# Differential attention between two feed-forwards: two slots in a turn, the first normalisation moved behind the weighing by V

## The chip, the cores and the metric

One Trainium2 chip, eight cores. Each core computes one of the eight sequences and holds all weights; nothing is exchanged between cores. The metric is the device time of the slowest core, in microseconds.

## The reference, cut

x has 512 rows of 128 numbers for each core. All arithmetic is float32.

```python
x = x + 0.5 * ffn(layernorm(x))
x = x + attention(layernorm(x))
x = x + 0.5 * ffn(layernorm(x))

def ffn(z):                                   # 8 experts, all used, 128 -> 512 -> 128
    return sum((silu(z @ Wg[e]) * (z @ Wu[e])) @ Wd[e] for e in range(8))

def attention(z):                             # 16 heads, D = 64
    Q = einsum('bse,hec->bhsc', z, Wq) + bq   # 128 columns a head: Q1 and Q2; K the same
    K = einsum('bse,hec->bhsc', z, Wk) + bk
    V = einsum('bse,hed->bhsd', z, Wv) + bv
    P = softmax(Q1 @ K1.T / 8) - lam * softmax(Q2 @ K2.T / 8)
    Y = concat_heads(P @ V) @ Wo + bo
    return 0.2 * (layernorm(Y) * gamma + beta)
```

## The kernel before, in words

Every product of the projections and of the scores is made of three: each operand is split into a high part that the fast float32 form of the matrix engine takes exactly, and a low part, the rest; high by high, low by high and high by low are summed in PSUM (`three_pass`). The transposes of the probabilities and the weighing by V are plain float32.

The program has three stages in a row: feed-forward, attention, feed-forward. The change lies in the attention. Its unit is the slot: one head and one tile of 128 query rows, 64 slots (16 heads by 4 tiles). For a slot i

- TensorE computes two score tiles of 128 by 512 (`score`, six matmuls on half the rows each) into `psA[i % 2]`, one bank for each softmax;
- VectorE takes the two negated row maxima (`maximum`);
- ScalarE makes the two exponentials `e1` and `e2` with the row sums (`exps`);
- VectorE takes the reciprocals of the two sums, 1/s1 and 1/s2 (`reciprocals`);
- the mixture e1/s1 - lam e2/s2 is formed in `e1`: GpSimd scales e1, scales e2 and adds; in some slots VectorE scales e2, in each fourth one it does the last step itself (`mix`);
- TensorE transposes it in four blocks into `psT` (`transpose_p`), ScalarE copies that to `probs_kq` (`copy_p`).

Heads go in pairs. When the eight slots of a pair are copied, `weigh_v` multiplies by V into `psO` in four steps, two slots apart; ScalarE and VectorE form the high and low part of the result, with bv added (`high_o`, `low_o`), and `project_o` adds the product by Wo into `psY`. All this is spread over the slots by fixed lags: `MIX`, `TURN`, `COPY`, `WEIGH`, `O_HIGH`, `O_LOW`, `O_PROJECT`. The q and k of the head after next, and in the first sixteen slots V, are filled into `psM` in between (`M_AT`, `fill_m`, `high_m`, `low_m`, `copy_v`).

Each engine has its own list of instructions, written out in this order, and runs it in order; it waits only on semaphores. VectorE for instance does in step i the maxima of slot i, then the reciprocals of slot i-1, then a mixing, a low part, a copy:

```python
for i in range(DVE_STEPS):
    if i < SLOTS:
        maximum(i)
    if (past := slot_due(i, MIX)) is not None:
        reciprocals(past)
```

The last pair is weighed and projected in two halves of 256 rows, since the layer norm of Y and of the next stage wait for it. Weights of the second feed-forward are loaded during the attention by SP's queue (`load_use`, a ring of two), and those of its first two experts are split into high and low parts there (`split_low` on GpSimd at the steps `LAST_SPLIT` and `LATE_STEP`, the casts on VectorE).

Of the kernel before, what the change touches and what calls it, by code (L numbers as in the profile page):

```python
# [66 lines left out]
def program(nc, m, ctx, X, Wq, bq, Wk, bk, Wv, bv, Wo, bo, gamma, beta, lam, Wg, Wu, Wd, out):  # L67
# [18 lines left out]
    E1, E2 = 5, 4  # L86
# [30 lines left out]
    neg_max, sums, recips = m.sb("neg_max", [P, E1, 2]), m.sb("sums", [P, E1, 2]), m.sb("recips", [P, E1, 2])  # L117
# [8 lines left out]
    o_hi, o_lo = m.sb("o_hi", [P, S], F32R), m.sb("o_lo", [P, S], F32R)  # L126
# [10 lines left out]
    psH = [psM[:, 0:HS], psO[:, 0:HS]]  # L137
# [19 lines left out]
    e1_scaled, e2_dve, e2_pool, probs_dve, probs_pool = (  # L157
        m.sem(n) for n in ("e1_scaled", "e2_dve", "e2_pool", "probs_dve", "probs_pool"))
# [59 lines left out]
    M_AT = {2 * n + 1: ("v", n) for n in range(2 * J)}  # L218
    for h in range(H - 2):
        early = {H - 4: (0, 1), H - 3: (-1, 0)}.get(h, (0, 2))  # L220
        M_AT[h * QT + early[0]] = ("k", h + 2)
        M_AT[h * QT + early[1]] = ("q", h + 2)
    M_ORDER = FIRST + [M_AT[i] for i in sorted(M_AT)]
    M_HEADS = [use for use in M_ORDER if use[0] != "v"]

# [32 lines left out]
    TURNED_LAST, COPIED_LAST = SLOTS + 1, SLOTS + 2  # L258
    HALF_AT = (COPIED_LAST, COPIED_LAST + 1)
    LAST_O_HIGH, LAST_PROJECT, LAST_Y, LAST_TURN = 1, 2, 3, 3  # L260
    SPARE_T = SLOTS - HALF_SLOTS
    ATTN_STEPS = HALF_AT[1] + LAST_TURN + 1
    DVE_STEPS = COPIED_LAST + 1
    LATE_U = NE + 1
    LATE_STEP = {20: 0, 24: 1, 28: 2}
    LAST_SPLIT = 10

    def slot_due(i, lag):
        return i - lag if 0 <= i - lag < SLOTS else None

    def turned_at(i):

        return [s for s in range(SLOTS) if min(s + TURN, TURNED_LAST) == i]

    def copied_at(i):

        return [s for s in range(SLOTS) if min(s + COPY, COPIED_LAST) == i]

    def pair_due(i, lags):
        for g in range(LAST):  # L280
            if i == 2 * QT * g + lags[g == LAST - 1]:
# [10 lines left out]
    def half_due(i, lag):  # L292
        return HALF_AT.index(i - lag) if i - lag in HALF_AT else None

    SCALED_V, SCALED_LESS, MIXED_V = (0, 2), (2,), (3,)
    COPIED_V = (SLOTS - 3, SLOTS - 1)

    def scaled_by_vector(i):  # L300
        return i == SLOTS - 1 or i % QT in SCALED_V and i % (2 * QT) not in SCALED_LESS

    def copied_by_vector(i):
        return i in COPIED_V

    def mixed_by_vector(i):
        return i % QT in MIXED_V

    def count(which, i):

        return sum(s % QT in which for s in range(i + 1))

    def pool_mixed(i):
        return i + 1 - count(MIXED_V, i)

    def e2_scaled(i):

        by_vector = sum(scaled_by_vector(s) for s in range(i + 1))
        return (e2_dve, by_vector) if scaled_by_vector(i) else (e2_pool, i + 1 - by_vector)

    def mixed(i):

        return (probs_dve, count(MIXED_V, i)) if mixed_by_vector(i) else (probs_pool, pool_mixed(i))
# [5 lines left out]
    def _(sp):  # L329
# [44 lines left out]
        for u in range(2, NE + RING):  # L374
            load_use(u)
            for n in (2 * u - 4, 2 * u - 3):
                if n < len(A_PIECES):
                    load_piece(n)
            if u == 3:
                load_biases()  # L380
        for u in range(NE + RING, PASSES * NE):
            load_use(u)
# [7 lines left out]
    def _(pool):  # L390
# [28 lines left out]
        def mix(i):  # L419

            r1, r2 = recips[:, i % E1, 0:1], recips[:, i % E1, 1:2]
            pool.wait_ge(recip_done, i + 1)
            if not mixed_by_vector(i):
                nc.gpsimd.tensor_scalar(e1[:, i % E1], e1[:, i % E1], r1, 1.0, ALU.mult, ALU.mult).then_inc(e1_scaled, 1)  # L424
            if not scaled_by_vector(i):
                nc.gpsimd.tensor_scalar(e2[:, i % E2], e2[:, i % E2], r2, minus_lam[:], ALU.mult, ALU.mult).then_inc(e2_pool, 1)  # L426
            if not mixed_by_vector(i):
                pool.wait_ge(e1_scaled, pool_mixed(i))
                pool.wait_ge(*e2_scaled(i))
                nc.gpsimd.tensor_tensor(e1[:, i % E1], e1[:, i % E1], e2[:, i % E2], ALU.add).then_inc(probs_pool, 1)  # L430
# [14 lines left out]
        for i in range(SLOTS + MIX):  # L445
            if (past := slot_due(i, MIX)) is not None:
                mix(past)
            if i == LAST_SPLIT:
                split_low(NE, 2)
            if i in LATE_STEP:  # L450
                split_low(LATE_U, LATE_STEP[i])
# [6 lines left out]
    def _(dve):  # L458
# [83 lines left out]
        def copy_v(use):  # L542
            half, st = divmod(use[1], J)
            dve.wait_ge(*filled(use))
            nc.vector.tensor_copy(v_sb[:, st, half * HV:(half + 1) * HV], v_of(psM[:])).then_inc(v_read_dve, 1)
# [6 lines left out]
        def reciprocals(i):  # L552
            dve.wait_ge(exp_done, 2 * i + 2)
            nc.vector.reciprocal(recips[:, i % E1], sums[:, i % E1]).then_inc(recip_done, 1)  # L554
            if scaled_by_vector(i):
                dve.wait_ge(recip_done, i + 1)
                nc.vector.tensor_scalar(e2[:, i % E2], e2[:, i % E2], recips[:, i % E1, 1:2], minus_lam[:],  # L557
                                        ALU.mult, ALU.mult).then_inc(e2_dve, 1)

        def mix(i):  # L560
            dve.wait_ge(*e2_scaled(i))
            nc.vector.scalar_tensor_tensor(e1[:, i % E1], e1[:, i % E1], recips[:, i % E1, 0:1], e2[:, i % E2],
                                           ALU.mult, ALU.add).then_inc(probs_dve, 1)
# [6 lines left out]

        def low_o(g):
            dve.wait_ge(o_hi_done, g + 1)
            nc.vector.scalar_tensor_tensor(o_lo[:], psO[:], bv_s[:, g:g + 1], f32(o_hi[:]), ALU.add, ALU.subtract).then_inc(o_lo_done, 1)  # L573

        def low_last_o(half):
            dve.wait_ge(o_hi_done, LAST + half + 1)
            nc.vector.scalar_tensor_tensor(o_lo[:, cols[half]], psH[half], bv_s[:, LAST:LAST + 1], f32(o_hi[:, cols[half]]), ALU.add, ALU.subtract).then_inc(o_lo_done, 1)

        def turned_y(j):
            half, n = divmod(j, HALF)  # L580
            return psH[half][:, n * P:(n + 1) * P]
# [19 lines left out]
        def attention():  # L601
# [4 lines left out]
            for i in range(DVE_STEPS):  # L606
                if i < SLOTS:
                    maximum(i)
                if i == 0:
                    low_m(FIRST[-1], FIRST_BANK[-1])  # L610
                if (past := slot_due(i, MIX)) is not None:
                    reciprocals(past)
                past = SLOTS - 1 if i == SLOTS else slot_due(i, MIX_V)
                if past is not None and mixed_by_vector(past) and (past < SLOTS - 1 or i == SLOTS):
                    mix(past)
                if (g := pair_due(i, O_LOW)) is not None:
                    low_o(g)
                if i - M_READ in M_AT:
                    use = M_AT[i - M_READ]
                    if use[0] != "v":  # L620
                        low_m(use)
                    elif on_vector(use):
                        copy_v(use)
                for past in copied_at(i):
                    if copied_by_vector(past):
                        copy_p(past)
                if i in LATE_STEP:
                    k = LATE_STEP[i]
# [5 lines left out]
            low_last_o(0)  # L634
            low_last_o(1)
            dve.wait_ge(residual_done, 1)
            output_stats(0)
            scale_output(0)
            output_stats(1)
# [33 lines left out]
    def _(act):  # L673
# [54 lines left out]
        def copy_v(use):  # L728
            half, st = divmod(use[1], J)
            act.wait_ge(*filled(use))  # L730
            nc.scalar.activation(v_sb[:, st, half * HV:(half + 1) * HV], v_of(psM[:]), ACT.Copy).then_inc(v_read_act, 1)
# [16 lines left out]
        def high_o(g):  # L748
            wait(act, wo_done, g)
            act.wait_ge(pv_done, g + 1)  # L750
            nc.scalar.activation(o_hi[:], psO[:], ACT.Identity, bias=bv_s[:, g:g + 1]).then_inc(o_hi_done, 1)

        def attention():
# [3 lines left out]
            for i in range(ATTN_STEPS):  # L757
                if i == COPY:
                    act.wait_ge(a_lo_done, len(A_PIECES))
                for past in copied_at(i):  # L760
                    if not copied_by_vector(past):
                        copy_p(past)
                if i - M_READ in M_AT:
                    use = M_AT[i - M_READ]
# [248 lines left out]
```

## Time and profile before

| | |
|---|---|
| median of 3 runs | 335.29 us (335.28 to 335.52) |
| the profiled execution | 335.48 us |
| its span on the slowest core | 333.3 us |
| TensorE busy | 319.3 us, 96% |
| VectorE busy | 262.1 us, 79% |
| ScalarE busy | 259.1 us, 78% |
| GpSimd busy | 218.8 us, 66% |

The span runs from the first to the last instruction of the slowest core; some 2 us of the time lie around it. Busy shares are means over three different stages, so the stage counts: the attention's first score set starts at 86.25 us, its last exponentials at 243.64 us. PE is TensorE, PEld its weight loads, DVE is VectorE, ACT is ScalarE, POOL is GpSimd, SP the engine that issues the transfers. L896 is line 896 of the kernel above. A row of the timeline gives start and length in us, engine, line, operation, what it writes and reads; xN means N instructions merged. Instructions of one engine overlap a little, so the distance between starts is the time that one costs.

### The profile page before, as it was taken

The numbers are of one execution on the slowest core, as the hardware profiler recorded it, in microseconds if no ns is written. First come the engines' busy times: TensorE is split into PE (matmuls) and PEld (weight loads), VectorE is DVE, ScalarE is ACT, GpSimd is POOL, SyncE is SP. The second block draws the span as 40 slices with busy tenths as digits, with TensorE's granted clock in tenths as the row PEclk, the third lists the DMA queues.
The fourth block names the chain that finished last, engine by engine and source line by source line (L and its number), as shares of the span: only waits on it lengthen the run. The fifth ranks groups of instructions, "written<-read, shape, count | busy, mean of one in ns | idle before, by whom it ended". The sixth has DMA issues, their size and how long they took to land.

```text
span 333.3 us, 5208 instructions; the slowest of 8 cores (332.0 to 333.3 us)
## 1 busy us (share of the span) xinstructions
PE 319.3 (96%) x1652; PEld 216.0 (65%) x1652; DVE 262.1 (79%) x496; ACT 259.1 (78%) x566; POOL 218.8 (66%) x203
## 2 busy tenths in 40 slices
PE   8999999999898999999999999999898999999996
PEld 8688788887455554555554555554467788888884
DVE  3876789886889898899988888988896676666663
ACT  2878888884689987999989899898854377777762
POOL 2535677993199796999998898879952135555510
PEclk9999999999999999999999999999999999999999
DMA  6486756430000030000300000000000003332000
GB/s 158 154 219 126 213 141 156 115 94 3 0 2 2 0 94 3 0 0 2 84 15 0 0 2 1 3 0 0 2 0 4 0 0 84 104 95 96 3 0 31
DMA packets 21532, 16.73 MB, mean 50 GB/s; under 512 B 3289, under 2 KB 17410, under 8 KB 21506
## 3 DMA queue, kind: packets, MB, share of 16 engines
q1 hardware_dynamic: 21506, 16.41, 18.5%
q8 instruction: 13, 0.21, 0.3%
q14 instruction: 13, 0.11, 0.1%
HBM read 16.14 MB, written 0.26 MB: 49 GB/s over the span
## 4 chain that ended last, share of the span: by engine, by line
PE 82%; DVE 11%; ACT 3%; POOL 1%; issue 1%; DVEq 0%; POOLq 0%; ACTq 0%
PE psA L896 13%; PE psA L35 9%; PE psO L922 8%; PE psA L36 8%; PE psA L39 8%; PE psT L913 8%; PE psY L35 5%; PE psY L39 5%; PE psY L36 5%; DVE neg_max L550 3%; PE psM L35 3%; PE psT L803 2%; DVE e L557 2%; PE psM L39 2%; PE psM L36 2%; DVE k_lo L540 1%
## 5 line engine op out<-in xcount | busy, mean ns | idle before, releaser
L550 DVE TENSOR_REDUCE neg_max<-psA 128x1 f32<-128x512 f32 x128 | 82.0, 682 | 10.5 <-PE psA L896 10.0
L739 ACT ACTIVATE e<-psA,neg_max 128x512 f32<-128x512 f32 x128 | 87.2, 695 | 3.1 <-DVE neg_max L550 2.5
L512 DVE TENSOR_TENSOR e<-psA,e 128x512 f32<-128x512 f32 x64 | 44.2, 691 | 36.1 <-ACT e L695 26.4
L430 POOL TENSOR_TENSOR e<-e 128x512 f32<-128x512 f32 x48 | 63.2, 1316 | 5.6
L695 ACT ACTIVATE e<-psA 128x512 f32<-128x512 f32 x64 | 38.3, 599 | 24.6 <-PE psA L39 22.7
L424 POOL TENSOR_SCALAR e<-e,recips 128x512 f32<-128x512 f32 x48 | 42.2, 879 | 18.6 <-DVE recips L554 18.5
L746 ACT ACTIVATE room<-psT 128x512 f32<-128x512 f32 x60 | 36.6, 610 | 9.2 <-PE psT L913 9.0
L402 POOL TENSOR_TENSOR wd_lo<-raw_d,wd_hi 128x512 fp32r<-128x512 f32 x15 | 20.9, 1394 | 31.9 <-ACT wd_hi L680 31.9
L913 PE MATMUL psT<-ident,e 128*128 128x128 f32 x240 | 39.3, 286 | 0.1
L913 PEld LDWEIGHTS psT<-ident,e 128*128 128x128 f32 x240 | 25.2, 140 | 21.9 <-issue 20.1
L402 POOL TENSOR_TENSOR wg_lo<-raw_g,wg_hi 128x512 fp32r<-128x512 f32 x15 | 21.9, 1460 | 20.7 <-ACT wg_hi L680 20.7
L896 PEld LDWEIGHTS psA<-k_hi,q_hi 64*128 64x128 f32 x128 | 11.9, 183 | 34.2 <-issue 17.8
L896 PE MATMUL psA<-k_hi,q_hi 64*128 64x512 f32 x128 | 32.0, 496 | 0.3 <-ACT e L739 0.3
L922 PE MATMUL psO<-room,v_sb 128*64 128x512 f32 x112 | 29.8, 616 | 1.3 <-DVE o_lo L573 1.3
L426 POOL TENSOR_SCALAR e<-e,recips,minus_lam 128x512 f32<-128x512 f32 x39 | 30.5, 782 | 0.2
L739 ACT ACTIVATION_READ_ACCUMULATOR e<-psA,neg_max 128x1 f32 x128 | 27.3, 213 | 0.0
L402 POOL TENSOR_TENSOR wu_lo<-raw_u,wu_hi 128x512 fp32r<-128x512 f32 x15 | 22.9, 1527 | 4.7 <-ACT wu_hi L680 4.7
L896 PE MATMUL psA<-k_hi,q_lo 64*128 64x512 f32 x128 | 25.5, 392 | 0.0
L896 PE MATMUL psA<-k_lo,q_hi 64*128 64x512 f32 x128 | 25.4, 391 | 0.0
L35 PE MATMUL psA<-z_hi,wg_hi 128*128 128x512 f32 x63 | 25.0, 397 | 0.2 <-POOL wu_lo L402 0.2
L36 PE MATMUL psA<-z_hi,wg_lo 128*128 128x512 f32 x63 | 25.0, 396 | 0.0
L35 PE MATMUL psA<-z_hi,wu_hi 128*128 128x512 f32 x63 | 24.8, 394 | 0.0
(178 smaller groups left out, 724.1 us busy)
## 6 DMA issues: line engine op xcount, KB each, us to landing
raw_g<-in_L_ffn_Wg_dram SPq DMA_DIRECT2D x16, 256.0 KB, 3.1
raw_u<-in_L_ffn_Wu_dram SPq DMA_DIRECT2D x16, 256.0 KB, 3.7
raw_d<-in_L_ffn_Wd_dram SPq DMA_DIRECT2D x16, 256.0 KB, 4.8
room<-in_L_attn_Wq_dram SPq DMA_DIRECT2D x4, 256.0 KB, 7.7
room<-in_L_attn_Wk_dram SPq DMA_DIRECT2D x4, 256.0 KB, 7.0
room<-in_L_attn_Wv_dram SPq DMA_DIRECT2D x2, 256.0 KB, 5.9
room<-in_L_attn_Wo_dram SPq DMA_DIRECT2D x2, 256.0 KB, 5.8
x_a<-in_L_attn_X_dram SPq DMA_DIRECT2D x2, 128.0 KB, 2.5
```

The lines of the kernel that those rows point to most:

```text
L35: nc.tensor.matmul(out, w_hi, m_hi, start=start, stop=False, skip_group_check=same_group)
L36: nc.tensor.matmul(out, w_lo, m_hi, start=False, stop=False, skip_group_check=same_group)
L39: return nc.tensor.matmul(out, w_hi, m_lo, start=False, stop=stop, skip_group_check=same_group)
L402: nc.gpsimd.tensor_tensor(w_lo[k][:, u % RING], raw[k][:, u % RING], f32(w_hi[k][:, u % RING]), ALU.subtract).then_inc(w_split, 1)
L424: nc.gpsimd.tensor_scalar(e1[:, i % E1], e1[:, i % E1], r1, 1.0, ALU.mult, ALU.mult).then_inc(e1_scaled, 1)
L430: nc.gpsimd.tensor_tensor(e1[:, i % E1], e1[:, i % E1], e2[:, i % E2], ALU.add).then_inc(probs_pool, 1)
L512: nc.vector.tensor_tensor(hid[:, g % 2], psU[g % 2], gate[:, g % 2], ALU.mult).then_inc(hid_done, 1)
L550: nc.vector.tensor_reduce(neg_max[:, i % E1, n:n + 1], psA[i % 2][:, n], axis=AX_X, op=ALU.max, negate=True).then_inc(max_done, 1)
L739: nc.scalar.activation(e, psA[i % 2][:, n], ACT.Exp, bias=neg_max[:, i % E1, n:n + 1], accum_out=sums[:, i % E1, n:n + 1]).then_inc(exp_do ...
L896: last = nc.tensor.matmul(psA[i % 2][:, softmax], q[rows, n, at], k[rows, n], start=step == 0, stop=step == 2)
L913: last = nc.tensor.matmul(bank_t(i)[:, kt], e1[:, i % E1, kt * P:(kt + 1) * P], ident[:], start=True, stop=True, is_transpose=True)
L922: last = nc.tensor.matmul(psO[head * D:(head + 1) * D], v_sb[:, kt, h], probs_kq[:, h % HB, kt], start=(kt == 0), stop=(kt == J - 1))
```

## The change

Work goes by turns of two slots, 32 turns. On each engine a turn does the same things as two slots did, in a new order: TensorE two score sets, one weighing step, two transposes (now into `psT` and `psY`), one fill; VectorE reciprocals, maxima, a low part of q or k, maxima, then one or two other things; ScalarE both slots' exponentials, then a high part and two copies.

For the first seven pairs the mixture isn't normalised by s1 any more. VectorE forms the ratio -lam s1/s2 (`ratio`, one small operation for a turn), GpSimd scales e2 by it and adds it to the untouched e1, in every slot. The factor 1/s1 of each query row is put on the weighed output: there queries lie along the free axis, so SP writes 1/s1 of the pair to a row in DRAM (`scale_rows`) and reads it back as a broadcast over 64 partitions for each head (`o_scale`), and VectorE multiplies `psO` by it into `o_raw` (`raw_o`), from which the high and the low part are taken. The last pair is normalised as before, GpSimd scaling e2 and VectorE doing the last step (`whole`).

The high and low parts of all pairs are kept (in the room of the q and k weights), and the projections come in the last turns and after them, into `psM`. V is filled in the first turns into `psO`, two of its tiles ahead of the first turn. VectorE copies one slot in eight. In SP's queue the transfers of the rows stand ahead of the weight loads from use 10 on.

The diff, cut to the parts named here; the order of each engine is shown without the conditions around it:

```diff
-    E1, E2 = 5, 4
+    E1, E2 = 6, 4
...
+    recips, ratio = m.sb("recips", [P, SLOTS, 2]), m.sb("ratio", [P, E1])
...
-    o_hi, o_lo = m.sb("o_hi", [P, S], F32R), m.sb("o_lo", [P, S], F32R)
+    o_raw, o_scale = m.sb("o_raw", [P, S]), m.sb("o_scale", [P, S])
+    scale_rows = nc.dram_tensor("scale_rows", (PAIRS, 2, S), F32, kind="Internal").ap()
+    o_hi, o_lo = ([w[:, 2 * g:2 * g + 2].rearrange("p h c -> p (h c)") for g in range(PAIRS)] for w in (wqk_hi, wqk_lo))
...
+    psH, psL = [psM[:, 0:HS], psO[:, 0:HS]], [psY[:, 0:HS], psO[:, 0:HS]]
+    psR = [psY[:, 0:HS], psA[0][:, 0, 0:HS]]
...
-    MIX, MIX_V, TURN, COPY, M_READ = 1, 3, 4, 5, 1
-    WEIGH = [(13, 13), (15, 13), (17, 14), (19, 14)]
-    O_HIGH, O_LOW, O_PROJECT = (20, 15), (21, 16), (22, 17)
+    TURNS = SLOTS // 2
+    for h in range(2, H):
+        M_AT[2 * h - 5], M_AT[2 * h - 4] = ("k", h), ("q", h)
+    V_EARLY = [(("v", 0), psY), (("v", 1), psT)]
+    V_AT = {n: ("v", n + 2) for n in range(2 * J - 2)}
+    TURN, COPY = 1, 2
+    WEIGH = [(6, 6), (7, 6), (8, 7), (9, 7)]
+    O_RAW, O_HIGH, O_LOW = 10, 11, 12
+    PROJECT = {28: (0,), 29: (1,), 30: (2,)}
...
-    LATE_STEP = {20: 0, 24: 1, 28: 2}
-    LAST_SPLIT = 10
+    LATE_TURN = {10: 0, 12: 1, 14: 2}
+    LAST_SPLIT = 5
...
-        return psT[:]
+        return psT[:] if i % 2 == 0 else psY[:].rearrange("p (k q) -> p k q", q=P)
-    SCALED_V, SCALED_LESS, MIXED_V = (0, 2), (2,), (3,)
-    COPIED_V = (SLOTS - 3, SLOTS - 1)
+    MIXED_V = ()
+    COPIED_V = (3,)
+    def whole(i):
+        return i >= 2 * QT * LAST
...
+        for g in range(LAST):
+            sp.wait_ge(ratio_done, QT * (g + 1))
+                for n in range(2):
+                    sp.dma_start(scale_rows[g, n].rearrange("(t p) -> p t", p=P),
+                                 recips[:, 2 * QT * g + QT * n:2 * QT * g + QT * (n + 1), 0]).then_inc(rows_out, DMA)
+            sp.wait_ge(rows_out, 2 * DMA * (g + 1))
+            wait(sp, o_raw_done, g)
+            for n in range(2):
+                sp.dma_start(o_scale[n * D:(n + 1) * D], scale_rows[g, n].rearrange("(a q) -> a q", a=1).to_broadcast([D, S])).then_inc(rows_in, DMA)
...
+                pool.wait_ge(ratio_done, i // 2 + 1)
+                nc.gpsimd.tensor_scalar(e2[:, i % E2], e2[:, i % E2], ratio[:, i % E1:i % E1 + 1], 1.0, ALU.mult, ALU.mult).then_inc(e2_scaled, 1)
+                pool.wait_ge(e2_scaled, count(scaled_by_pool, i))
                 nc.gpsimd.tensor_tensor(e1[:, i % E1], e1[:, i % E1], e2[:, i % E2], ALU.add).then_inc(probs_pool, 1)
...
+            dve.wait_ge(exp_done, 4 * t + 4)
+            nc.vector.reciprocal(recips[:, two], sums[:, ring]).then_inc(recip_done, 1)
+                dve.wait_ge(recip_done, t + 1)
+                nc.vector.scalar_tensor_tensor(ratio[:, ring], sums[:, ring, 0], minus_lam[:], recips[:, two, 1],
+                                               ALU.mult, ALU.mult).then_inc(ratio_done, 1)
+        def raw_o(g):
+            dve.wait_ge(rows_in, 2 * DMA * (g + 1))
+            dve.wait_ge(pv_done, g + 1)
+            wait(dve, o_lo_done, g)
+            nc.vector.tensor_tensor(o_raw[:], psO[:], o_scale[:], ALU.mult).then_inc(o_raw_done, 1)
...
-            nc.vector.scalar_tensor_tensor(o_lo[:], psO[:], bv_s[:, g:g + 1], f32(o_hi[:]), ALU.add, ALU.subtract).then_inc(o_lo_done, 1)
+            nc.vector.scalar_tensor_tensor(o_lo[g], o_raw[:], bv_s[:, g:g + 1], f32(o_hi[g]), ALU.add, ALU.subtract).then_inc(o_lo_done, 1)
...
+                    reciprocals(t - 1)
+                    maximum(2 * t)
+                    low_m(M_AT[t - 2])
+                    maximum(2 * t + 1)
+                    copy_v(V_AT[t - 1])
+                    raw_o(g)
+                            mix(past)
+                        copy_p(past)
                     low_o(g)
...
+            reciprocals(TURNS - 1)
+            mix(SLOTS - 2)
+            mix(SLOTS - 1)
+            low_o(LAST - 2)
+            raw_o(LAST - 1)
+            low_o(LAST - 1)
+            low_last_o(0)
...
+                    exps(2 * t)
+                    exps(2 * t + 1)
+                    high_m(M_AT[t - 1])
                         copy_p(past)
+                    copy_v(V_AT[t - 1])
                     high_o(g)
+            copy_p(SLOTS - 4)
+            copy_p(SLOTS - 3)
+            high_o(LAST - 1)
+            high_last_o(0)
+            copy_p(SLOTS - 2)
+            copy_p(SLOTS - 1)
+            high_last_o(1)
+            turn_y(0)
+            turn_y(1)
...
+                    score(2 * t + 2)
+                    score(2 * t + 3)
                         weigh_v(g, kt)
+                    transpose_p(2 * (t - TURN))
+                    transpose_p(2 * (t - TURN) + 1)
+                    fill_m(M_AT[t])
+                    fill_m(V_AT[t], psO[:])
+                for g in PROJECT.get(t, ()):
                     project_o(g)
+            weigh_last(0)
+            transpose_p(SLOTS - 2)
+            transpose_p(SLOTS - 1)
+            project_o(LAST - 4)
+            project_o(LAST - 3)
+            project_o(LAST - 2)
+            weigh_last(1)
+            project_o(LAST - 1)
+            project_last(0)
+            project_last(1)
+            turn_y_back(0)
+            turn_y_back(1)
```

## Rows read from the trace of the kernel before

**Rows 1.** The page of the profiled execution, its first line.

```profile
span 333.3 us, 5208 instructions; the slowest of 8 cores (332.0 to 333.3 us)
```

**Rows 2.** Busy time by stage: stretch, its length, then us busy (and instructions) of each engine.

```profile
86.25:124.94 38.69, 34.73 (x190) 19.76 (x189) 35.78 (x67) 33.89 (x84) 30.82 (x32) 1.00 0.07 21
163.00:201.90 38.90, 38.72 (x224) 20.73 (x224) 34.30 (x69) 36.36 (x90) 35.66 (x36) 1.00 0.08 21
```

**Rows 3.** Timeline of TensorE in mid attention: start, length, instruction.

```profile
187.84 0.50 PE L896 MATMUL psA<-k_hi,q_hi 64*128 64x512 f32 x2
188.18 0.39 PE L896 MATMUL psA<-k_lo,q_hi 64*128 64x512 f32 x2
188.41 0.39 PE L896 MATMUL psA<-k_hi,q_lo 64*128 64x512 f32 x2
188.74 0.66 PE L913 MATMUL psT<-ident,e 128*128 128x128 f32 x4
189.15 0.48 PE L35 MATMUL psM<-z_hi,wqk_hi 128*128 128x512 f32 x1
...
190.02 0.50 PE L896 MATMUL psA<-k_hi,q_hi 64*128 64x512 f32 x2
...
190.92 0.66 PE L913 MATMUL psT<-ident,e 128*128 128x128 f32 x4
191.51 1.08 PE L922 MATMUL psO<-room,v_sb 128*64 128x512 f32 x4
192.51 0.50 PE L896 MATMUL psA<-k_hi,q_hi 64*128 64x512 f32 x2
```

**Rows 4.** Timeline of attention, links from one engine to the next; in brackets idle before.

```profile
93.94 0.69 ACT L739 ACTIVATE e<-psA,neg_max 128x512 f32<-128x512 f32 x1
...
94.86 0.50 PE L896 MATMUL psA<-k_hi,q_hi 64*128 64x512 f32 x2 [0.33 <-ACT e L739]
...
126.31 0.74 DVE L540 SCALAR_TENSOR_TENSOR q_lo<-psM,bq_s,q_hi 128x512 fp32r<-128x512 f32 x1
126.97 1.27 DVE L550 TENSOR_REDUCE neg_max<-psA 128x1 f32<-128x512 f32 x2
...
127.76 0.69 ACT L739 ACTIVATE e<-psA,neg_max 128x512 f32<-128x512 f32 x1 [0.20 <-DVE neg_max L550]
...
128.44 0.68 ACT L739 ACTIVATE e<-psA,neg_max 128x512 f32<-128x512 f32 x1
...
188.84 1.29 DVE L550 TENSOR_REDUCE neg_max<-psA 128x1 f32<-128x512 f32 x2 [1.07 <-PE psA L896]
...
243.64 0.69 ACT L739 ACTIVATE e<-psA,neg_max 128x512 f32<-128x512 f32 x1
...
244.45 0.17 DVE L554 RECIPROCAL recips<-sums 128x2 f32<-128x2 f32 x1
244.65 0.66 DVE L557 TENSOR_SCALAR e<-e,recips,minus_lam 128x512 f32<-128x512 f32 x1
```

**Rows 5.** Timeline of VectorE and GpSimd, sums of exponentials.

```profile
101.99 0.73 DVE L562 SCALAR_TENSOR_TENSOR e<-e,recips 128x512 f32<-128x512 f32 x1
...
120.77 0.68 POOL L424 TENSOR_SCALAR e<-e,recips 128x512 f32<-128x512 f32 x1
121.54 1.27 POOL L430 TENSOR_TENSOR e<-e 128x512 f32<-128x512 f32 x1
...
122.00 1.35 DVE L562 SCALAR_TENSOR_TENSOR e<-e,recips 128x512 f32<-128x512 f32 x1
```

**Rows 6.** DMA issues: times issued, KB, us from issue to landing.

```profile
raw_lam<-in_L_attn_lam_dram SPq DMA_DIRECT2D x1, 0.5 KB, 11.2
```

**Rows 7.** Timeline of the end of the attention.

```profile
250.38 1.90 PE L936 MATMUL psO<-room,v_sb 128*64 128x256 f32 x16
...
253.93 0.50 DVE L467 BATCH_NORM_STATS2 bn<-psM 128x6 f32<-128x128 f32 x2 [0.56 <-PE psM L867]
...
255.34 0.49 DVE L467 BATCH_NORM_STATS2 bn<-psO 128x6 f32<-128x128 f32 x2
```

More of the change, by code:

```diff
@@ L380, in _ @@
                 load_biases()
+        for g in range(LAST):
+            slots = slice(2 * QT * g, 2 * QT * (g + 1))
+            sp.wait_ge(ratio_done, QT * (g + 1))
+            with nc.allow_non_contiguous_dma("one value for each row of a score tile"):
+                for n in range(2):
[5 more added lines that the diff above has]
+                sp.dma_start(o_scale[n * D:(n + 1) * D], scale_rows[g, n].rearrange("(a q) -> a q", a=1).to_broadcast([D, S])).then_inc(rows_in, DMA)
         for u in range(NE + RING, PASSES * NE):
@@ L444, in _ @@
             norm_scale(norm)
[L445 to L448, printed above, removed]
+        for t in range(TURNS):
+            mix(2 * t)
+            mix(2 * t + 1)
+            if t == LAST_SPLIT:
                 split_low(NE, 2)
-            if i in LATE_STEP:
-                split_low(LATE_U, LATE_STEP[i])
+            if t in LATE_TURN:
+                split_low(LATE_U, LATE_TURN[t])
         for norm in NORMS[4:]:
@@ L605, in attention @@
                 low_m(use, bank)
[L606 to L616, printed above, removed]
[L617 to L628 removed]
+            for t in range(TURNS):
+                if t > 0:
+                    reciprocals(t - 1)
+                if t < TURNS:
+                    maximum(2 * t)
+                    if t == 0:
+                        low_m(FIRST[-1], FIRST_BANK[-1])
+                if t - 2 in M_AT:
+                    low_m(M_AT[t - 2])
+                if t < TURNS:
+                    maximum(2 * t + 1)
+                if t == 0:
+                    for use, bank in V_EARLY:
+                        if on_vector(use):
+                            copy_v(use, bank)
+                if t - 1 in V_AT and on_vector(V_AT[t - 1]):
+                    copy_v(V_AT[t - 1])
+                if (g := pair_due(t, O_RAW)) is not None:
+                    raw_o(g)
+                if t > 0:
+                    for past in (2 * t - 2, 2 * t - 1):
+                        if mixed_by_vector(past):
+                            mix(past)
+                for past in (2 * t - 2 * COPY, 2 * t - 2 * COPY + 1):
+                    if past >= 0 and copied_by_vector(past):
+                        copy_p(past)
+                if (g := pair_due(t, O_LOW)) is not None:
+                    low_o(g)
+                if t in LATE_TURN:
+                    k = LATE_TURN[t]
@@ L957, in attention @@
             score(0)
-            for i in range(ATTN_STEPS):
-                if i + 1 < SLOTS:
-                    score(i + 1)
-                for past in turned_at(i):
-                    transpose_p(past)
-                if i in M_AT:
-                    pe.wait_ge(*read(M_ORDER[M_ORDER.index(M_AT[i]) - 1]))
-                    fill_m(M_AT[i])
+            score(1)
+            for n, (use, bank) in enumerate(V_EARLY):
+                if bank is psT:
+                    pe.wait_ge(*read(FIRST[0]))
+                fill_m(use, FIRST_BANK[0] if bank is psT else bank[:])
@@ L966, in attention @@
+            pe.wait_ge(*read(FIRST[-1]))
+            fill_m(M_AT[-1])
+            for t in range(TURNS):
+                if t + 1 < TURNS:
+                    score(2 * t + 2)
+                    score(2 * t + 3)
                 for kt, lag in enumerate(WEIGH):
-                    if (g := pair_due(i, lag)) is not None:
+                    if (g := pair_due(t, lag)) is not None:
                         weigh_v(g, kt)
-                if (g := pair_due(i, O_PROJECT)) is not None:
-                    project_o(g)
```

200 lines of the change are left out of this document (91 added, 109 removed).

## Prediction

> **What bounds the kernel now.** The page first [rows 1]: the span is 333.3 us of an execution of 335.48, and 335.48 is 0.19 above the median of the runs, 335.29; the sum below is made against 335.48 and lowered by 0.19 at the end. Next the busy time by stage [rows 2]. The second row is sixteen slots in the middle of the attention: TensorE 38.72 of 38.90 us, ScalarE 36.36, GpSimd 35.66, VectorE 34.30. So two slots take 4.86 us, and TensorE sets it. The first row, the attention's first sixteen slots, is looser: TensorE 34.73 of 38.69. Then TensorE's timeline inside that middle stage [rows 3], to see what the 4.86 is made of. From start to start: a score set 0.90, transposes 0.41 before a fill and 0.59 before a weighing, a fill 0.87, a weighing step 1.00. Two slots are 0.90+0.59+1.00+0.90+0.41+0.87 = 4.67; eight such pairs are 37.4, and the two projections in the window are the other 1.5 us, some 0.75 each. There is no gap to win there: a gain must come from cheaper TensorE work, from the loose start, or from work moved elsewhere.
>
> **The change on TensorE.** The multiplications are the same. Two things move. The projections leave the turns (0.75 in four turns, 0.19 a turn) for the end. And two score sets stand together, as two transposes do. Inside a score set the pairs start 0.34, 0.23 and 0.33 us apart [rows 3]: entering and leaving the set costs about 0.1 each over the 0.23 of the middle pair. Two sets in one go are then 0.34+4x0.23+0.33 = 1.59, not 1.80; two transposes are 0.41+0.41 to 0.59+0.41. A turn is 1.59+1.00+0.82+0.87 = 4.28 at the least and 4.67 where joining saves nothing. The Trainium skill says why in "TensorEngine Tiling (Array Packing)", Key Properties: a change of tiling mode drains the engine. The scores use half the rows at a time, so by that page a turn has fewer drains than two slots had; the rows' 0.33 against 0.23 agrees, and the sum by it would be the 4.28 end.
>
> **The new loop of VectorE and ScalarE.** Inside a turn VectorE does, in order: reciprocals of the turn before (it waits for their exponentials), the ratio, two maxima, a low part of q or k, two maxima. The next turn's reciprocals wait for the exponentials of the last of these, so this is a closed loop. Its links [rows 4], with X the start of a turn's last exponential (243.64): the reciprocals start at X+0.81 (244.45); an operation that waits for the reciprocal comes 0.20 later (244.65), so the ratio X+1.01; the ratio is taken like a reciprocal, so the first maximum X+1.1; two maxima 1.2 (1.27 long, with the next operation starting 0.08 ahead of an end, as after the low part), the low part 0.66 (126.31 to 126.97), so the second slot's maxima X+2.95; the second exponential 1.47 after its first maximum (126.97 to 128.44). The loop is 4.42 us. TensorE needs 0.92 from X to the next score set (93.94 to 94.86) and a maximum comes 1.00 after its score set (187.84 to 188.84): that path gives the same to 0.1. ScalarE's busy time, 36.36/8 = 4.55 for two slots [rows 2], loses one copy in eight, about 0.15; it just fits. So a turn lies between 4.42 and 4.67; I take 4.47, near the loop, because the joined score sets leave TensorE below it. Before, it was 4.86.
>
> **GpSimd and the shared path.** GpSimd loses the scaling of the first exponentials and gains the slots that VectorE scaled or mixed: per slot a scaling (0.68) and a sum (1.27), the sum starting 0.77 after the scaling [rows 5]; two slots take about 4.2 from the ratio. That fits in 4.42, barely. But an operation of VectorE that reads two SBUF tensors waits for GpSimd: the same sum takes 0.73 alone (101.99) and 1.35 when GpSimd's addition started first (121.54 to 122.81), ending 0.54 after that addition [rows 5]. The Trainium skill has this in "SBUF — State Buffer", two separate sides: the pair of ports that both engines use is an exclusive lock for a whole instruction; the rows agree. It is what speaks against this change. The ratio reads two SBUF tensors, and so does the low part of O now, which read PSUM before.
> - Four splits of feed-forward weights go to GpSimd between turns (5, 10, 12, 14). A split is an addition, 1.27 or more, and begins just as the next ratio is due: 1.1 us of delay each, 4.4.
> - Five low parts of O (turns 12, 16, 20, 24, 28) come right after the last maximum, when GpSimd's second addition has just begun. They end some 0.65 later than the loop leaves room for: 3.3.
> - Three casts of weights (turns 10, 12, 14), SBUF to SBUF behind another operation: about 0.4 each, 1.2.
> Sum 8.9 us, of which a loop with slack would swallow part; nothing, if so small an operation as the ratio is never held. I take 8.9 for turns 6 to 28.
>
> **What costs nothing, and its cover.** Multiplying the weighed output by the scale rows (about 0.7) and copying one slot in eight on VectorE stand one to a turn after the last maximum, in the 1.1 us while ScalarE makes that slot's exponentials. The ring of six is only room. The scale rows go out as two transfers of 512 four-byte values and come back as two broadcasts, on SP's queue. The trace has no write to DRAM inside the attention; the nearest row is the load of lam, 128 four-byte pieces, 11.2 us to landing behind other loads [rows 6]. Out and back at that price are 22.4 us; between a pair's last reciprocals and its multiplication lie six turns, 27 us, and four turns, 18 us, for the way back alone, since one buffer is used. Below, nothing. For the last such pair the way back has only some 9 us: at most 2 us late. Behind it in SP's queue wait the weight loads of uses 10 and 11, first needed some expert's time into the second feed-forward, over 20 us later; uncovered they would hold that expert's splits.
>
> **Start and end.** The first score set is at 86.25 [rows 2]; maximum 87.25, low part, second maxima 89.1, so X of turn 0 is 90.6. To turn 6: six turns of 4.47 and 0.8 for the copies of V on ScalarE, 27.6: 118.2. Turns 6 to 28: 22x4.47 = 98.3 and 8.9: 225.4. Turns 28 to 31 have no low part, but a projection on TensorE and two mixings a turn on VectorE: 4.4+4.4+4.8 = 13.6: X of the last turn is 239.0, against 243.64 [rows 4].
> Then the end. Before, from there to the first statistics of y (253.93) are 10.29 us [rows 4, 7]. Now VectorE has after X: two mixings left over (1.4), the reciprocals, GpSimd's two scalings (0.68 each), two mixings, a low part and the last multiplication, about 0.7 each: X+5.6. ScalarE can only then do the high part of pair 6, and behind it in its queue half a high part and the last two copies: 3x0.67+0.4, X+8.1. The last weighing waits for those; from its start to the statistics of its half took 4.96 (250.38 to 255.34) [rows 7]. Both halves of y are now turned after it: X+13.0, 2.8 us more than before. The three projections that fill this stretch, and those behind the last weighing, lie beside that chain; without that cover seven would be 5.2 us.
> So the statistics come at 252.0, 1.9 us earlier; behind them nothing changes. 335.48-1.9-0.19 = 333.4.
>
> **Rivals.**
> 1. The lock hardly matters (the ratio is too small to be held, the low parts fall into GpSimd's gaps): without the ratio's 4.4 and the casts' 1.2 it is 327.8, without all 8.9 it is 324.5. For it: reciprocals, with one SBUF input, are never long. Against: [rows 5].
> 2. Joining saves nothing on TensorE: a turn of 4.67, 4.4 us more for 22 turns and 1.2 for the first six, but 0.2 of slack a turn takes some 4 of the lock's 8.9: 335, no change.
> 3. Slower: ScalarE becomes the bound. Its order in a turn (four exponentials, a high part, two copies) begins each turn's exponentials late by whatever the copies cost. Busy 4.55 for two slots now [rows 2]; with half of the 0.32 us of idle that it has today kept, 4.7 a turn: 28x0.23 = 6.4 more, 340. It decides from a turn of 4.54 on (1.9/28 above 4.47). For it: its margin is the smallest. Against: exponentials start 0.68 apart though 0.69 long (127.76, 128.44).
> 4. The scale rows come late, each by a few us: the next weighing waits for the multiplication, and TensorE stands. At 1 us a pair, 7 more: 340.
>
> **Chances and range.** A change under 0.2% (0.67 us) can't be told from none here. My forecast has 0.55 (331 to 336: faster 0.36, same 0.11, slower 0.08), the first rival 0.18 (faster), the second 0.07 (0.03, 0.02, 0.02), the third 0.15 and the fourth 0.05 (slower). Faster 0.57, same 0.13, slower 0.30. The unknown terms are the turn (4.42 to 4.67: -1.4 to +5.6), the lock (-8.9 to 0) and the end (-1 to +2). Range 326.0 to 339.5, which leaves out the deep end of the first rival and the far ends of the last two; the forecast's own is 331 to 336.
>
> **What would show it.** Score sets 1.6 us for two in TensorE's timeline; a turn near 4.5, with longer ones at 5, 10 to 14 and each fourth; ratios and low parts of O ending about 0.1 and 0.5 us after an addition of GpSimd; the scale rows landing long before their multiplication; last exponential near 239, statistics 13 us later. The prediction is wrong if ratios never wait (then 324.5 to 328), if ScalarE has no idle left in a turn, or if TensorE waits for the multiplication.

## The result, and the profile after

The change made the kernel slower: 347.85 us (mean of four executions, 345.15 to 350.09) against 335.39, a ratio of 1.037 (95% interval 1.028 to 1.046). Forecast were 333.4 us, in a range of 326.0 to 339.5. In some executions of every kernel, the one before too, the cores of one die or of both show a lower granted clock and take some per cent longer; times in this document are compared between executions of a like clock. The profiled execution took 346.28 us. The first line of its page, and from its list of DMA queues and issues the lines that are new or moved:

```profile
span 344.5 us, 5154 instructions; the slowest of 8 cores (338.4 to 344.5 us)
...
q8 instruction: 13, 0.21, 0.4%
...
o_scale<-scale_rows SPq DMA_DIRECT2D x14, 128.0 KB, 9.3
```

The loss has a place. Below, the attention of the kernel after by stretches, in the columns of [rows 2]: turns 6 to 28, each from the start of its last exponential; then, inside that, turn 18 to 19, turns 19 to 22, turn 22 to 23; last, turns 28 to 31.

```profile
116.44:234.06 117.62, 104.20 (x599) 57.14 (x597) 93.28 (x174) 97.06 (x244) 91.21 (x93) 0.97 0.15 14
178.79:186.94 8.15, 5.05 (x28) 2.98 (x27) 4.26 (x9) 4.30 (x13) 4.85 (x5) 0.90 0.22 23
186.94:201.28 14.34, 14.34 (x85) 8.05 (x83) 11.77 (x24) 13.31 (x36) 10.85 (x12) 0.94 0.08 7
201.28:210.69 9.41, 5.04 (x28) 2.85 (x27) 4.25 (x9) 4.29 (x13) 4.85 (x5) 0.92 0.07 19
234.06:246.69 12.63, 12.06 (x75) 6.48 (x73) 12.53 (x22) 11.28 (x33) 5.49 (x7) 1.00 0.07 10
```

Turns 6 to 28 take 117.62 us instead of the forecast 107.2. Single turns have 8.15 and 9.41 us in which no engine is busy for more than about 5: TensorE, VectorE and ScalarE stand. With such a stand TensorE's granted clock falls (mean 0.90 and 0.92 in these turns, 0.94 in the three behind the first of them, between its levels of 1.2 and 2.4 GHz), so those three turns are full of matmuls (14.34 of 14.34 us) that take longer. The stands of turns 18 and 22, in the timeline:

```profile
166.00 0.92 SPq L374 DMA_DIRECT2D scale_rows<-recips  x2
...
179.31 0.40 PE L932 MATMUL psA<-k_hi,q_lo 64*128 64x512 f32 x2
...
179.80 0.22 DVE L557 SCALAR_TENSOR_TENSOR ratio<-sums,minus_lam,recips 128x2 f32<-128x2 f32 x1
...
180.51 1.08 PE L965 MATMUL psO<-room,v_sb 128*64 128x512 f32 x4
...
182.93 1.26 POOL L429 TENSOR_TENSOR e<-e 128x512 f32<-128x512 f32 x1
183.41 0.69 ACT L750 ACTIVATE k_hi<-psM,bk_s 128x512 fp32r<-128x512 f32 x1 [3.85 <-remote]
183.48 1.29 DVE L549 TENSOR_REDUCE neg_max<-psA 128x1 f32<-128x512 f32 x2 [3.46 <-remote]
183.52 1.09 SPq L379 DMA_DIRECT2D o_scale<-scale_rows  x2
...
184.69 0.63 PE L953 MATMUL psT<-ident,e 128*128 128x128 f32 x4 [3.10 <-issue]
...
201.77 1.31 SPq L379 DMA_DIRECT2D o_scale<-scale_rows  x2
...
207.16 0.69 ACT L750 ACTIVATE k_hi<-psM,bk_s 128x512 fp32r<-128x512 f32 x1 [5.12 <-remote]
```

ScalarE, VectorE and SP's queue all begin again within 0.11 us. The first two waited 3.85 and 3.46 us for what the profile calls "remote": another core or a queue that it doesn't know; the scores of these maxima were done at 179.7. GpSimd, whose ratio had come, worked through the stand. SP's line is the one that waited for the four-byte writes of the rows to be complete: they were issued at 166.00, so they took 17.5 us, the longest of the seven pairs. The last two lines are of the stand of turn 22. By then this core's own writes were complete, since SP had issued the reading back that waits for them at 201.77; yet ScalarE stood until 207.16. All eight cores write such rows, and whose transfers held this core up then isn't shown. The four longest groups of such waits in the list of waits of 84 to 262 us (in total, times, longest), and the wait that I had feared:

```profile
ACT k_hi L750 <- remote: 9.0, 2, 5.1
DVE neg_max L549 <- remote: 8.7, 3, 4.7
ACT room L770 <- remote: 4.5, 1, 4.5
DVE room L574 <- remote: 2.9, 1, 2.9
...
DVE o_raw L580 <- DMA o_scale<-scale_rows: 0.8, 1, 0.8
```

The third of these lies in the tail: the copy at 251.94 comes 4.47 us late, and the first statistics of y, the row that answers to 253.93 of [rows 7], come at 264.98:

```profile
251.94 0.60 ACT L770 ACTIVATE room<-psT 128x512 f32<-128x512 f32 x1 [4.47 <-remote]
...
264.98 0.50 DVE L466 BATCH_NORM_STATS2 bn<-psY 128x6 f32<-128x128 f32 x2 [1.72 <-PE psY L903]
```

Against the forecast: to turn 6 1.8 us less, turns 6 to 28 10.4 more, turns 28 to 31 1.0 less, the tail 5.3 more (18.29 for 13.0): statistics 13.0 us later than the 252.0 forecast. The cores differ: turns 6 to 28 take 117.1 to 118.9 us on six of them, 112.7 on one and 109.1 on one.

### The profile page after: what moved, and what is told of

Its sections match the earlier page's. It is cut to its first block, busy times and chain, and to the rows that moved or that the text cites. A ratio compares the mean times of both kernels' runs of the same rounds, so it can differ in the third digit from the quotient of the medians.

```text
span 344.5 us, 5154 instructions; the slowest of 8 cores (338.4 to 344.5 us)
## 1 busy us (share of the span) xinstructions
PE 317.0 (92%) x1652; PEld 218.9 (64%) x1652; DVE 253.3 (74%) x471; ACT 255.8 (74%) x561; POOL 200.3 (58%) x188
## 4 chain that ended last, share of the span: by engine, by line
PE 68%; DVE 20%; issue 4%; ACT 3%; POOL 1%; another core or an unknown queue 1%; DVEq 0%; ACTq 0%; POOLq 0%
DVE neg_max L549 9%; PE psA L35 8%; PE psA L932 8%; PE psA L36 8%; PE psA L39 8%; PE psO L965 5%; PE psY L35 4%; PE psY L39 4%; PE psY L36 4%; PE psT L953 3%; PE psM L35 3%; ACT e L763 2%; PE psY L953 2%; PE psM L39 2%; PE psM L36 2%
## 5 line engine op out<-in xcount | busy, mean ns | idle before, releaser
L763 ACT ACTIVATE e<-psA,neg_max 128x512 f32<-128x512 f32 x128 | 87.2, 694 | 14.4 <-DVE neg_max L549 11.7
L429 POOL TENSOR_TENSOR e<-e 128x512 f32<-128x512 f32 x56 | 71.7, 1280 | 4.7
L427 POOL TENSOR_SCALAR e<-e,ratio 128x512 f32<-128x512 f32 x56 | 39.0, 696 | 35.2 <-DVE ratio L557 33.3
L401 POOL TENSOR_TENSOR wd_lo<-raw_d,wd_hi 128x512 fp32r<-128x512 f32 x15 | 20.2, 1347 | 32.5 <-ACT wd_hi L704 32.5
L953 PEld LDWEIGHTS psT<-ident,e 128*128 128x128 f32 x124 | 13.0, 140 | 34.6 <-issue 31.8
L953 PE MATMUL psT<-ident,e 128*128 128x128 f32 x124 | 20.2, 285 | 11.3 <-issue 10.2
L36 PE MATMUL psA<-z_hi,wu_lo 128*128 128x512 f32 x63 | 24.7, 393 | 0.0
L724 ACT ACTIVATE k_hi<-e 128x512 fp32r<-128x512 f32 x39 | 24.3, 624 | 0.4 <-DVE e L511 0.4
```

Source lines behind the costliest of these rows:

```text
L36: nc.tensor.matmul(out, w_lo, m_hi, start=False, stop=False, skip_group_check=same_group)
L401: nc.gpsimd.tensor_tensor(w_lo[k][:, u % RING], raw[k][:, u % RING], f32(w_hi[k][:, u % RING]), ALU.subtract).then_inc(w_split, 1)
L427: nc.gpsimd.tensor_scalar(e2[:, i % E2], e2[:, i % E2], ratio[:, i % E1:i % E1 + 1], 1.0, ALU.mult, ALU.mult).then_inc(e2_scaled, 1)
L763: nc.scalar.activation(e, psA[i % 2][:, n], ACT.Exp, bias=neg_max[:, i % E1, n:n + 1], accum_out=sums[:, i % E1, n:n + 1]).then_inc(exp_do ...
L953: last = nc.tensor.matmul(bank_t(i)[:, kt], e1[:, i % E1, kt * P:(kt + 1) * P], ident[:], start=True, stop=True, is_transpose=True)
```

## The experiments

Theory A: the way of the scale rows through DRAM makes the engines stand, though it is off their path. Theory B, the rival: the loop by two slots, with its port locks, is that slow by itself. The measure is turn 6 to turn 28 as above: it lies inside the attention, where TensorE's clock is 1.00 in every row below but those of kernels with stops. Where stops make the cores differ, the table has the core whose page is shown and the range over all eight. The kernel before stands in brackets where it took another time or where there is no ratio.

| kernel | turns 6 to 28, us | time, us | ratio to before (95%) |
|---|---|---|---|
| before | 109.32 | 335.39 | 1 |
| after | 117.62 (109.1 to 118.9) | 347.85 | 1.037 (1.028 to 1.046) |
| no rows | 105.78 | 331.49, 332.83 | (before 335.15 to 335.56) |
| rows written only | 122.35 (109.7 to 122.4) | 351.41 | (before 335.15 to 335.56) |
| rows read back only | 105.80 | 331.80 | (before 335.15 to 335.56) |
| turned rows | 105.96 | 331.86 | 0.990 (0.988 to 0.992) |
| pieces to SBUF | 105.78 | 340.01, 340.07 | (before 343.44 to 343.85) |
| pieces spread | 121.73 (109.8 to 121.7) | 352.05 | (before 343.44 to 343.85) |
| a quarter of the pieces | 111.20 (109.2 to 113.8) | 345.20 | (before 343.44 to 343.85) |
| 1024 pieces of 128 bytes | 105.98 | 332.15 | 0.990 (0.989 to 0.992) |
| pieces 512 bytes apart | 105.78 | 331.70 | 0.989 (0.987 to 0.990) |
| 64 apart; 16 apart | 105.84; 105.77 | | |
| turned rows, late splits | 102.36 | 328.86 | 0.981 (0.979 to 0.983) |

**Which transfer.** Four kernels. No rows: both transfers of each pair are left out.

```diff
-                    sp.dma_start(scale_rows[g, n]..., recips[...]).then_inc(rows_out, DMA)
...
-                sp.dma_start(o_scale[...], scale_rows[g, n]...).then_inc(rows_in, DMA)
+        nc.gpsimd.memset(o_scale[:], 1.0).then_inc(rows_in, 1)
```

> Left out: the rows of 1/s1 are neither written to DRAM nor read back; the scale is 1.0 throughout, so the division by s1 is missing for the first seven pairs. Waits and the multiplication stay in place. Theory A (the rows' transfers through DRAM jam what ScalarE, VectorE and the SP queue fetch): the three stops of 3 to 5 us between 140 and 208 us and the one near 250 us are gone, TensorE's granted clock stays at 1.00 there, turn 6 to turn 28 takes 104 to 106 us instead of 116.7, and the time is 333 to 337 us. Theory B (the loop by two slots and its port locks cost the time themselves): 345 to 351 us.

Rows written only: the second of these lines is left out, the first stays.

> Left out: the rows are written to DRAM and waited for, but not read back; the scale is 1.0. Theory A in the form that the writing of 1024 four-byte pieces per pair does the harm: stops as in the changed kernel, 346 to 352 us. In the form that the reading back does it: no stops, 333 to 337 us. Theory B: 345 to 351 us, whichever way, but then without the stops.

Rows read back only: the writes are replaced by fourteen of 2 KB, once.

```diff
+                sp.dma_start(scale_rows[pair, n].rearrange("(a q) -> a q", a=1), ones_row[:]).then_inc(rows_out, DMA)
```

> Left out: the rows in DRAM hold 1.0, written once in 2 KB pieces ahead of the attention; each pair still reads its two rows back to 64 partitions each. If the four-byte writing does the harm: 333 to 338 us without stops, and the reads land in 3 to 5 us. If the reading back does it: stops of 3 to 5 us as in the changed kernel, 345 to 352 us.

Turned rows: a pair's reciprocals stand in 32 columns, are transposed, and go out as rows of 32.

```diff
+                    nc.vector.transpose(turned_r[:], recips[:, g].rearrange("p s n -> p (s n)")).then_inc(turned_done, 1)
...
+                for b in range(4):
+                    sp.dma_start(scale_rows[g].rearrange("n (t b r) -> b (n t) r", t=QT, r=32)[b],
+                                 turned_r[32 * b:32 * b + 16:2, :]).then_inc(rows_out, DMA)
```

> Nothing is left out: VectorE turns the reciprocals of a pair in blocks of 32 by 32 (one more instruction per pair, under 0.3 us) so that the rows go out as 32 pieces of 128 bytes instead of 1024 of 4. Theory A with the writing to blame: no stops, the writes land in under 5 us, 333 to 338 us, near the kernel without rows. With the reading back to blame, or theory B: 345 to 352 us.

Turns 6 to 28 of the four, one row each:

```profile
117.93:223.71 105.78, 101.62 (x598) 54.92 (x597) 95.12 (x174) 96.70 (x243) 91.15 (x93) 1.00 0.00 1
```
```profile
117.20:239.55 122.35, 106.64 (x599) 58.45 (x597) 91.75 (x174) 96.73 (x244) 91.69 (x93) 0.93 0.03 1
```
```profile
118.19:223.99 105.80, 101.60 (x598) 54.97 (x597) 95.15 (x174) 96.72 (x244) 91.18 (x93) 1.00 0.05 14
```
```profile
117.63:223.59 105.96, 101.68 (x599) 54.97 (x597) 95.27 (x180) 96.73 (x243) 91.24 (x93) 1.00 0.05 14
```

ScalarE's work is the same in all four (96.7 us); only where four-byte pieces are written do the turns take 122 us, and the clock falls to a mean of 0.93. Theory B is out: the loop takes 105.8. The reading back, sixty-four times as many bytes (256 KB a pair for 4), costs nothing. Not one wait on "remote" is left in the kernel without rows or with turned ones.

**Which property of the writes.** Pieces to SBUF, from rows written only:

```diff
-                    sp.dma_start(scale_rows[g, n].rearrange("(t p) -> p t", p=P),
+                    sp.dma_start(aside[:, g, n, :, 0],
```

> Left out: as in the kernel that only writes the rows, they are not read back and the scale is 1.0; and the same 1024 four-byte pieces per pair go to an SBUF tile instead of DRAM. Theory A1 (what hurts is the writing of four-byte pieces to DRAM): no stops, cores at 329 to 330 us, 331 to 333 us in all. Theory A2 (any 1024 four-byte pieces hurt, wherever they go: the queues' work): stops as before, 345 to 352 us.

```profile
118.20:223.98 105.78, 101.63 (x598) 54.94 (x597) 95.11 (x174) 96.73 (x244) 91.20 (x93) 1.00 0.03 1
```

So 1024 four-byte pieces do no harm as such; their median landing there is 2.0 us. Pieces spread: each turn's 256 go out when it ends.

```diff
+                sp.dma_start(scale_rows[g, n].rearrange("(t p) -> p t", p=P)[:, 2 * half:2 * half + 2],
+                             recips[:, 2 * t:2 * t + 2, 0]).then_inc(rows_out[g % 2], DMA)
```

> Nothing is left out: the same four-byte pieces to DRAM, but 256 after each turn instead of 1024 after every fourth; the reading back is issued at the same point as in the changed kernel's steady part. If the burst is what hurts (the memory takes 256 pieces in a turn of 4.5 us): 331 to 336 us. If the number of pieces is what hurts (12 to 20 us for 1024 is about a turn for each 256, so the memory is busy nearly all the time): 345 to 360 us, with smaller stops in every turn.

Spreading doesn't help: turn 0 to turn 28, in the row below (of core 5), takes 150.59 us, about as much as with the pieces in bursts (149.94 on the core shown of rows written only), where it takes 133.40 without rows. The stops begin before turn 6 already.

```profile
88.95:239.54 150.59, 129.68 (x744) 74.32 (x745) 116.14 (x220) 123.25 (x308) 113.81 (x116) 0.95 0.07 12
```

A quarter of the pieces: `[:, 0:2]` of the first row alone, once a pair.

> Left out: only the first two of eight score tiles of each pair have their 256 values written to DRAM, nothing is read back, the scale is 1.0. If the cost is in proportion to the pieces: a quarter of the 17 to 20 us that writing them all cost, 335 to 337 us. If up to some number the memory swallows them: 331 to 333 us, as without rows.

```profile
117.92:229.12 111.20, 103.65 (x599) 56.10 (x597) 95.01 (x174) 96.89 (x244) 91.95 (x93) 0.98 0.02 1
```

A quarter costs 3.4 to 8.0 us by core (mean 5.1), where all of them cost 3.9 to 16.6 (mean 12.8): 256 pieces a pair don't go free either, and the cost does not shrink as fast as the number.

**Size, or nearness.** To the kernel with turned rows, 1024 pieces of 128 bytes a pair were added:

```diff
+                for n in range(8):
+                    sp.dma_start(aside[g, n], block_r[:]).then_inc(aside_out, DMA)
```

> Nothing is left out; added to the kernel with turned rows: with each pair 1024 further pieces of 128 bytes (eight transfers of 16 KB) go to DRAM and are waited for. If the number of pieces to DRAM is what hurts: as many stops as with 1024 of four bytes, 345 us or more. If it is their size of four bytes, which several share a line of the memory: no stops, attention's turns as in the kernel with turned rows, turn 6 to turn 28 106 us.

And the four-byte pieces were laid apart, the tensor in DRAM 128 times as large and only column 0 written:

```diff
-                    sp.dma_start(scale_rows[g, n].rearrange("(t p) -> p t", p=P),
+                    sp.dma_start(scale_rows[g, n, :, 0].rearrange("(t p) -> p t", p=P),
```

> Left out: as in the kernel that only writes the rows, they are not read back and the scale is 1.0; the 1024 four-byte pieces per pair are laid 512 bytes apart in DRAM instead of side by side. If pieces hurt because many queues write into the same line of memory at once: no stops, turn 6 to turn 28 106 us, the writes done in under 5 us. If a write of four bytes is slow wherever it lies: stops as before, turn 6 to turn 28 115 us or more, the time 345 us or more.

```profile
118.01:223.99 105.98, 101.70 (x598) 54.98 (x597) 95.32 (x180) 96.87 (x244) 91.27 (x93) 1.00 0.10 20
```
```profile
118.09:223.87 105.78, 101.61 (x598) 55.01 (x597) 95.06 (x174) 96.83 (x243) 91.16 (x93) 1.00 0.03 1
```

Neither does harm. The same number of pieces, of the same size, from the same place, land in a median of 4.3 us when they lie apart. So it is that four-byte pieces lie side by side. How near is too near, by the same edit with 16 columns and with 4:

> Left out: as in the kernel that only writes the rows (not read back, scale 1.0); the four-byte pieces lie 64 bytes apart. If only pieces that meet in one block of 64 bytes or fewer hold each other up: as with 512 bytes, turn 6 to turn 28 106 us, time 331 to 333 us. If the block is larger (128 to 512 bytes, 2 to 8 pieces in one): some of the stops, turn 6 to turn 28 107 to 115 us.

> Left out: as before; the four-byte pieces lie 16 bytes apart, so that four meet in 64 bytes and the row of a pair covers 16 KB. If blocks of 16 bytes or fewer are what they meet in: turn 6 to turn 28 106 us. If blocks of 32 or 64 bytes: fewer stops than with pieces side by side, turn 6 to turn 28 107 to 113 us, time 333 to 342 us.

```profile
123.15:228.99 105.84, 101.62 (x598) 54.96 (x597) 95.18 (x174) 96.86 (x243) 91.31 (x93) 1.00 0.03 1
```
```profile
123.06:228.83 105.77, 101.61 (x598) 54.98 (x597) 95.08 (x174) 96.85 (x243) 91.15 (x93) 1.00 0.03 1
```

Already 16 bytes apart the harm is gone, though four pieces then meet in 64 bytes; I had expected a wider block. The limit lies between 4 and 16 bytes, where no run was made. Whether it counts that pieces meet in a block of 16 bytes, or how many meet in a longer stretch (512 in 2 KB side by side, 512 in 8 KB at 16 bytes), the runs don't tell apart.

**The lock, and a better kernel.** Turned rows, with GpSimd's four splits of weights moved behind turns 27 to 30:

```diff
-            if t == LAST_SPLIT:
+            if t == 27:
                 split_low(NE, 2)
-            if t in LATE_TURN:
-                split_low(LATE_U, LATE_TURN[t])
+            if t >= 28 and t < 31:
+                split_low(LATE_U, t - 28)
```

> Nothing is left out: rows turned by VectorE as before (32 pieces of 128 bytes), and GpSimd's four splits of feed-forward weights, done after turns 5, 10, 12 and 14, are moved behind turns 27 to 30, where GpSimd no longer adds. If the splits hold up the ratios as forecast (1.1 us each, 4.4): the turns with 5.3 to 5.5 us among turns 7 to 16 shrink to 4.5 and the time is 326 to 329 us. If they were covered: 331 to 332 us, as with the splits in their place.

On a chip where the kernel before takes 343.6 us, its turns 6 to 28 take 102.41 us and its time is 0.981 (0.979 to 0.982) of before. This kernel and the one with turned rows alone, both beside the kernel before on one chip:

> Nothing is left out; the kernel with turned rows and late splits once more, beside the kernel before on the same chip. From its turns (3.4 us less than with the splits in their place, for turns 6 to 28): 328 us where the kernel before takes 335.4, a ratio of 0.978.

> Nothing is left out; the kernel with turned rows once more. From its undisturbed cores (329.3 us against 333.0 of the kernel before): 331.5 us where the kernel before takes 335.4, a ratio of 0.989.

The ratio's instructions, min/median/max in ns, with turned rows and then with late splits as well, and below it the latter's turns 6 to 28:

```profile
L562 DVE SCALAR_TENSOR_TENSOR ratio<-sums,minus_lam,recips x28: 220/222/1193, 91.1 to 220.0; 128x2 f32<-128x2 f32 x28
```
```profile
L562 DVE SCALAR_TENSOR_TENSOR ratio<-sums,minus_lam,recips x28: 220/221/223, 91.3 to 216.7; 128x2 f32<-128x2 f32 x28
...
117.93:220.29 102.36, 100.43 (x598) 54.90 (x597) 91.70 (x180) 96.41 (x244) 86.34 (x89) 1.00 0.05 14
```

With the splits in their place four ratios take 0.91 to 1.19 us, up to five times their length; with late splits none does, and the turns take 3.6 us less. At 328.86 us this kernel is 6.6 us faster than before (335.49 there) and 3.0 faster than the one with turned rows alone. Its ratio, 0.979 to 0.983, is clear of no change; whether it reaches 2% is not.

## Why the prediction was wrong

**The step that failed** is the one headed "What costs nothing, and its cover". It priced the scale rows' way by when they land, bounded by 11.2 us [rows 6], and found six turns to hide it. The landing was indeed hidden, though the writes took 17.5 us in the rows above: the multiplication waited for the rows once, 0.8 us, for the last pair. So the step put the rows' cost at nothing because nothing waits for them. What it never asked is what the pieces do to others while they are under way. On the core shown they cost turns 6 to 28 117.62-105.96 = 11.7 us and the tail 18.29-13.89 = 4.4 (with turned rows the statistics come at 250.12, after a last exponential at 236.23). The lam row was also a wrong neighbour: a read, and of one value.

**The rest of the sum** can be judged by the kernel with turned rows, where only that is mended; it takes 331.9 us, inside the forecast's own 331 to 336. That it comes so near is in part luck: against the forecast turns 6 to 28 are 1.2 us shorter, turns 28 to 31 1.0 shorter and the tail 0.9 longer.

- Two joined score sets: 1.59 forecast, 95.19-93.60 = 1.59 in the kernel after, early in the attention, where TensorE waits for nothing between them.

```profile
93.60 0.49 PE L932 MATMUL psA<-k_hi,q_hi 64*128 64x512 f32 x2
...
94.86 0.40 PE L932 MATMUL psA<-k_hi,q_lo 64*128 64x512 f32 x2
95.19 0.66 PE L953 MATMUL psT<-ident,e 128*128 128x128 f32 x4
```

- The turn: 4.47 forecast; last exponentials of turns 8 and 9 of the kernel after are 4.48 apart.

```profile
127.37 0.68 ACT L763 ACTIVATE e<-psA,neg_max 128x512 f32<-128x512 f32 x1
...
131.85 0.68 ACT L763 ACTIVATE e<-psA,neg_max 128x512 f32<-128x512 f32 x1
```

- The lock: 8.9 forecast; with turned rows turns 6 to 28 take 105.96, and 22x4.48 is 98.6, so 7.4. The splits are 3.6 of it (forecast 4.4). The other 3.8 is a remainder that no run took away (forecast 4.5, for low parts of O and casts): the turns with these (10, 12, 14, 16, 20 and 24) are 3.0 longer than 4.48. With turned rows, a ratio of usually 0.22 us that began in a split took 1.19 and ended 0.02 after it. The Trainium skill's rule in "SBUF — State Buffer", two separate sides, that the shared ports are locked for a whole instruction, agrees.

```profile
142.19 1.29 POOL L403 TENSOR_TENSOR wg_lo<-raw_g,wg_hi 128x512 fp32r<-128x512 f32 x1
142.31 1.19 DVE L562 SCALAR_TENSOR_TENSOR ratio<-sums,minus_lam,recips 128x2 f32<-128x2 f32 x1
```

- The start: last exponential of turn 0 at 88.87 in the kernel after, 1.7 us ahead of the 90.6 (89.2 to 90.7 on the other cores); from there to turn 6 27.57, forecast 27.6. Turns 28 to 31: 12.6 for 13.6. The tail: 13.9 for 13.0.

**The rivals.** The first (lock hardly matters, 324.5 to 328) is out by the 7.4 us; taking its splits away gave 3.6 of them back. The second is out by the 1.59. In the third ScalarE should have been the bound: with turned rows it is busy 96.73 of 105.96 us, and in the whole attention it waited 28 times, 11.7 us in all, for VectorE's maxima. So it doesn't set the turn. The fourth came nearest, in that it blamed the rows; but its price hung on TensorE waiting for the multiplication, which it didn't.

## What to carry to other kernels

A transfer that nothing waits for is not free: ask what its pieces meet in memory. A column of values taken from many partitions, which would lie side by side in DRAM four bytes at a time, should first be turned on chip, into pieces of 128 bytes; one transpose a pair (turns 6 to 28 longer by 0.2 us) saved 16.0 us here. And work of GpSimd that isn't due belongs where VectorE has no two-input operation waiting behind it.

## What the runs showed of the hardware that was not expected

Seven batches of 1024 four-byte writes to DRAM cost nothing when 16 bytes apart, and 4 to 17 us of turns 6 to 28, by core, when side by side. The Trainium skill, "DMA: Bandwidth & Descriptors", Specifications, says that a transfer under 512 bytes makes the DMA engine read, modify and write. No cost of that kind shows in turns 6 to 28 with 128 bytes (105.98 us), nor with four bytes that lie apart (105.77); if pieces of one block must be merged one after another, the rule would explain why only near ones hurt, but no run here shows the merging itself.

Why engines stop that have nothing to do with the transfer stays open. Instruction packets do get slower, 0.4% of the span on their first queue above, for 0.3% with pieces 512 bytes apart, but the stop at 180 us of the kernel after has none under way on its core. In the kernel that only writes the rows, the trace's own records of semaphore updates, some 5 in a usual microsecond, are all but absent around the stops (none from 184 to 188 us on the core shown), while TensorE still works. In the kernel after, ScalarE's four longest stands begin at 141.93, 179.56, 202.05 and 247.47 us, and each begins in a gap without such records that is already 0.7 to 3.4 us old (from 139.42, 176.15, 200.19 and 246.81). Some records are missing for good: of 224 landings of the rows' writes 186 are in the trace.

The Trainium skill says, in "NOTIFIC — the notification-queue block", that such a block appends its records to a ring in memory (section 1, The block in one page), and that its internal pipeline holds back rather than lose a record inside (section 7.1). No run shows that this happens here, and it would not explain the missing ones. If it does happen, the stops are partly the recording's; every time here is of a recorded execution, so whether an unrecorded one would pay for them stays open.
